# Aggregation of a graph layer unrolled, in steps of one row tile times 2048 columns

**Profile.** The page is one execution under the profiler, slowest core; times in us unless marked ns, Lnnn a source line. Parts: engine busy times, 40 slices in busy tenths (PEclk is TensorE's granted clock), DMA queues, the critical chain, the costliest instruction groups (busy, mean ns, idle before and its releaser), DMA issues.

```text
span 764.1 us, 11805 instructions
## 1 busy us (share of the span) xinstructions
PE 680.4 (89%) x3752; PEld 581.6 (76%) x3752; DVE 569.1 (74%) x973; ACT 499.9 (65%) x563; POOL 135.7 (18%) x279
## 2 busy tenths in 40 slices
PE   2058989879899798999999999999999999999997
PEld 1046868768687587777777888998799999998986
DVE  6839889879798897998989757788665555555553
ACT  3898899978899888899985326565543333333332
POOL 6120200202102002020011136644100000000000
PEclk9999999989999989999999999999999999999999
DMA  8997899978898897899957012235214242424220
GB/s 318 420 385 294 317 364 359 349 302 341 317 369 338 350 346 297 328 374 345 353 184 296 6 42 70 98 97 193 97 56 139 69 138 69 138 69 136 72 83 18
DMA packets 37504, 170.72 MB, mean 223 GB/s; under 512 B 3495, under 2 KB 23112, under 8 KB 23112
## 3 DMA queue, kind: packets, MB, share of 16 engines
q1 hardware_dynamic: 33416, 111.33, 38.4%
q0 software_dynamic: 4032, 58.72, 20.4%
HBM read 163.74 MB, written 6.29 MB: 223 GB/s over the span
## 4 chain that ended last, share of the span: by engine, by line
PE 53%; issue 20%; ACT 14%; DVE 6%; POOL 5%; DMA 1%; ACTq 1%; DVEq 1%; POOLq 0%; SPq 0%
PE ps L346 16%; PE ps L348 16%; PE ps L347 16%; ACT row L665 4%; PE ps L1464 4%; ACT ahi L674 3%; ACT row L659 3%; ACT gf L682 2%; DVE aggT L1060 1%; DVE mn L947 1%; POOL xc L612 1%; POOL pw L535 1%; ACT Ghi L685 1%; DVE cmp L898 1%; DMA xc<-in_x_dram 1%
## 5 line engine op out<-in xcount | busy, mean ns | idle before, releaser
L346 PE MATMUL ps<-ahi,Ghi 128*128 128x512 f32 x512 | 206.9, 404 | 59.8 <-DVE aggT L1060 31.8
L347 PE MATMUL ps<-alo,Ghi 128*128 128x512 f32 x512 | 204.8, 400 | 0.0
L348 PE MATMUL ps<-ahi,Glo 128*128 128x512 f32 x512 | 204.6, 400 | 0.0
L970 DVE TENSOR_TENSOR alo<-raw,ahi 128x1024 fp32r<-128x1024 f32 x128 | 153.8, 1225 | 36.4 <-ACT ahi L674 29.7
L346 PEld LDWEIGHTS ps<-ahi,Ghi 128*128 128x128 f32 x512 | 99.6, 194 | 87.3 <-issue 66.7
L674 ACT ACTIVATE ahi<-raw 128x1024 fp32r<-128x1024 f32 x128 | 130.8, 1050 | 47.1 <-PE ps L348 47.0
L659 ACT ACTIVATE row<-row 128x4096 f32<-128x4096 f32 x32 | 115.7, 3614 | 11.9 <-DMA row<-in_adj_dram 10.8
L348 PEld LDWEIGHTS ps<-ahi,Glo 128*128 128x128 f32 x512 | 99.4, 194 | 21.6
L347 PEld LDWEIGHTS ps<-alo,Ghi 128*128 128x128 f32 x512 | 99.6, 195 | 20.6
L853 ACT ACTIVATE PTh<-ps 128x512 fp32r<-128x512 f32 x64 | 38.2, 599 | 96.3 <-PE ps L1464 96.3
L665 ACT ACTIVATE row<-row,nboff 128x4096 f32<-128x4096 f32 (+1 forms) x32 | 91.3, 2854 | 13.3 <-POOL nboff L551 13.3
(11 more groups left out here) (154 smaller groups left out, 1101.1 us busy)
## 6 DMA issues: line engine op xcount, KB each, us to landing
raw<-in_adjT_dram SPq DMA_DIRECT2D x64, 1024.0 KB, 8.8
row<-in_adj_dram POOLq DMA_DIRECT2D x28, 2048.0 KB, 9.4
adjr<-in_adj_dram SPq DMA_DIRECT2D x16, 1024.0 KB, 5.2
row<-in_adj_dram SPq DMA_DIRECT2D x4, 2048.0 KB, 17.2
xg<-in_x_dram SPq DMA_DIRECT2D x16, 256.0 KB, 6.4
xc<-in_x_dram SPq DMA_DIRECT2D x8, 512.0 KB, 3.8
out_dram<-x SPq DMA_DIRECT2D x4, 512.0 KB, 2.8
x_scratch<-x SPq DMA_DIRECT2D x4, 512.0 KB, 5.0
```

The costliest lines, as they stand in the source:

```text
L346: e.matmul(o, lh, rh, start=first, stop=False)
L347: e.matmul(o, lh, rl, start=False, stop=False)
L348: return e.matmul(o, ll, rh, start=False, stop=last)
L970: dve.tensor_tensor(alo[c % 2][:, t, :], raw[c % 4][:, t, :], ahi[c % 2][:, t, :].bitcast(F32), ALU.subtract).then_inc(split_lo, 1)
```

**Timings so far.**

| | before |
|---|---|
| time, median of 3 runs | 765.25 us (763.91 to 767.57) |
| the profiled execution's time, and its span | 765.85 us, 764.1 us |
| TensorE matmul busy | 680.4 us (89%) |
| TensorE weight loads busy | 581.6 us (76%) |
| VectorE busy | 569.1 us (74%) |
| ScalarE busy | 499.9 us (65%) |
| GpSimd busy | 135.7 us (18%) |
| DMA | 170.72 MB, 223 GB/s over the span |

**Computes.**

```python
def _L0_gnn_ref(x, adj, W, b):
    deg = adj.sum(axis=1)
    dis = (deg + EPS) ** (-0.5)
    a_norm = dis[:, None] * adj * dis[None, :]
    h = a_norm @ x
    return h @ W.T + b

def _L1_gnn_ref(x, b, edge_encoding, ptr, Wq, bq, Wk, bk, Wv, bv):
    ...
    mask = graph_id[:, None] == graph_id[None, :]
    ...
    a = jnp.where(mask, query @ key.T * scale, 0.0)
    scores = (a + b + edge_encoding) * jnp.where(mask, 1.0, -1000000.0)
    softmax = jax.nn.softmax(scores, axis=-1) * mask
    return softmax @ value

h = jnp.maximum(_layernorm(x, axis=-1), 0.0)
x = x + _L0_gnn_ref(h, adj, L0_gnn_W, L0_gnn_b)
h = jnp.maximum(_layernorm(x, axis=-1), 0.0)
x = x + _L1_gnn_ref(h, adj, adj, L1_gnn_ptr, ...)
```

**Change tried.** The aggregation is unrolled into 64 sweeps. A sweep is one row tile times 2048 columns and fills all eight PSUM banks, 24 matmuls as before; the rows go in groups of 2, 2 and then 4, and a group's banks are added to `aggT` after its last sweep. The first two such sets are copied instead, and `aggT` is no longer zeroed. The last four row tiles go in eight sweeps of 512 columns. Low parts are written over the raw block, in six buffers, and `ahi` has three. GpSimd writes the high part of every odd sweep, and the low part of every eighth. The degree no longer is part of the feature scale of a group: it scales each row tile's features in the split, so a row tile waits for its own row alone; the two first rows are summed in halves. GpSimd makes the features, and VectorE the products for the exponentials. Row loads are issued by ScalarE, into three buffers instead of four. For 15 of the 16 upper row tiles the minimum and the exponentials leave the aggregation and are done in the attention stage, from a second load of 1 MB each. The loops of the attention stage are unrolled.

```diff
 KD = D // P
 TILES = N // P
-GRP = 4
+GRP = 2
 GROUPS = TILES // GRP
-CW = 512
+CW = 2048
 CHUNKS = N // CW
 STEPS = GROUPS * CHUNKS
-CT = CW // P
+QW = 512
+NQ = N // QW
+CT = QW // P
 HALF = N // 2
-HCH = CHUNKS // 2
+HCH = NQ // 2
 HT = TILES // 2
 BANKS = 8
 UB = 4
...
+GS = (2, 2, 4, 4, 4, 4, 4, 4, 4)
+XR = 4
+XGROUPS = TILES // XR
+SWEEPS = 2 * TILES
+TAIL = SWEEPS - NQ
+RING_A = 3
+RING_G = 8
+RAWS = 6
+ROWPOS = (0, 1, 3, 4, 7, 8, 9, 10, 12, 13) + tuple(2 * r - 5 for r in range(10, 24)) + (43, 45, 46, 48, 50, 51, 53, 54)
...
+EARLY = 15
...
+def hi_on_pool(w):
+    return w % 2 == 1
+
+
+def lo_on_pool(w):
+    return w % 8 == 5 and w < TAIL
...
-        raw = [sb(f"raw{i}", [P, GRP, CW], F32) for i in range(4)]
-        regS = cursor[0]
-        ahi = [sb(f"ahi{i}", [P, GRP, CW], F32R) for i in range(2)]
-        alo = [sb(f"alo{i}", [P, GRP, CW], F32R) for i in range(2)]
...
+        raw = [sb(f"raw{i}", [P, CW], F32) for i in range(RAWS)]
+        alo = [sb(f"alo{i}", [P, CW], F32R, regW + 4 * CW * i) for i in range(RAWS)]
+        ahi = [sb(f"ahi{i}", [P, CW], F32R) for i in range(RING_A)]
+        Ghi = sb("Ghi", [P, RING_G, D], F32R)
+        Glo = sb("Glo", [P, RING_G, D], F32R)
...
-        row = [sb(f"row{i}", [P, N], F32) for i in range(4)]
+        row = [sb(f"row{i}", [P, N], F32) for i in range(3)]
+        xg = [sb(f"xg{i}", [P, XR, D], F32) for i in range(2)]
+        gf = [sb(f"gf{i}", [P, D], F32) for i in range(2)]
...
+            def load_raw(w):
+                if w >= RAWS:
+                    sp.wait_ge(sweep_done, w - RAWS + 1)
+                if w < TAIL:
+                    r, sc = SWEEP[w][0], SWEEP[w][1]
+                    block_rows = (r // 2 * CHUNKS + sc) * P
+                    sp.dma_start(raw[w % RAWS][:, :], adjT[block_rows:block_rows + P, r % 2 * CW:r % 2 * CW + CW])\
+                      .then_inc(raw_loaded[w % RAWS], 16)
+                    return
+                c = w - TAIL
+                for h in range(2):
+                    block_rows = ((LAST_ROWS // 2 + h) * CHUNKS + c // 4) * P
+                    part = adjT[block_rows:block_rows + P, :].rearrange("p (b i) -> p b i", b=2)
+                    sp.dma_start(raw[w % RAWS][:, 2 * QW * h:2 * QW * h + 2 * QW].rearrange("p (b i) -> p b i", b=2),
+                                 part[:, :, QW * (c % 4):QW * (c % 4) + QW]).then_inc(raw_loaded[w % RAWS], 16)
+
...
+            def load_off(p):
+
+                if p >= 3:
+                    sp.wait_ge(offexp_done, p - 2)
+                sp.dma_start(offr[(p - 1) % 2][:, :], adj[upper_rows(p), 0:HALF]).then_inc(off_loaded[(p - 1) % 2], 16)
...
+            def features(r):
+
+                m, b = r // XR, r % XR
+                if r >= 2:
+                    pool.wait_ge(g_lo, r - 1)
+                pool.tensor_scalar(gf[r % 2][:, :], xg[m % 2][:, b, :], hs[m % 2][:, 0, b:b + 1],
+                                   hs[m % 2][:, 1, b:b + 1], ALU.mult, ALU.add).then_inc(gf_link, 1)
+                pool.wait_ge(gf_link, r + 1)
+                pool.tensor_scalar(gf[r % 2][:, :], gf[r % 2][:, :], 0.0, None, ALU.max).then_inc(gf_done, 1)
...
+            def split(w):
+
+                pool.wait_ge(raw_loaded[w % RAWS], raw_count(w))
+                if w >= RING_A:
+                    pool.wait_ge(sweep_done, w - RING_A + 1)
+                pool.tensor_copy(ahi[w % RING_A][:, :], raw[w % RAWS][:, :]).then_inc(hi_pool, 1)
+                if lo_on_pool(w):
+                    pool.wait_ge(hi_pool, hi_rank(w))
+                    pool.tensor_tensor(alo[w % RAWS][:, :], raw[w % RAWS][:, :], ahi[w % RING_A][:, :].bitcast(F32),
+                                       ALU.subtract).then_inc(lo_pool, 1)
...
-            def greatest_off(r, tile):
-
-                wait_alone(pool, mn_done, r + 1)
-                pool.tensor_tensor(nboff[:, bass.ds(tile, 1)], mn[:, bass.ds(tile, 1)], off1[:, :], ALU.mult)\
-                    .then_inc(nb_done, 1)
...
+                act.dma_start(row_of(r)[:, :], adj[rows_of(tile_of(r)), :])\
+                   .then_inc(row_loaded[2 if r % 2 else r // 2 % 2], 16)
...
-            def split(s, c, h):
-
-                act.wait_ge(raw_loaded[c % 4], s * 4 - (c % 4) * 4 + 16)
-                act.wait_ge(units, s * 3 + 2 * h + 1)
-                t = slice(2 * h, 2 * h + 2)
-                act.activation(ahi[c % 2][:, t, :], raw[c % 4][:, t, :], ACT.Copy).then_inc(split_hi, 1)
...
+            def split(w, part=slice(0, CW)):
+
+                act.wait_ge(raw_loaded[w % RAWS], raw_count(w))
+                if w >= RING_A:
+                    act.wait_ge(sweep_done, w - RING_A + 1)
+                act.activation(ahi[w % RING_A][:, part], raw[w % RAWS][:, part], ACT.Copy).then_inc(hi_act, 1)
...
+            def scaled(r):
+
+                act.wait_ge(dis_done, r + 1)
+                act.wait_ge(gf_done, r + 1)
+                if r >= RING_G:
+                    act.wait_ge(sweep_done, LAST_USE[r - RING_G] + 1)
+                act.activation(Ghi[:, r % RING_G, :], gf[r % 2][:, :], ACT.Copy, scale=dis[:, col(tile_of(r))])\
+                   .then_inc(g_hi, 1)
...
+                if w == 0:
+                    rowsum(0)
+                    for k in range(4):
+                        act.wait_ge(gid_full, k + 1)
+                        act.activation(gidrow[:, QW * k:QW * k + QW], ps[4 + k][:, :], ACT.Copy)\
+                           .then_inc(gid_copied_act, 1)
+                if w == 0:
+                    split(0, slice(0, HALF // 2))
+                    scaled(0)
+                    split(0, slice(HALF // 2, HALF))
+                elif w < SWEEPS and not hi_on_pool(w):
+                    split(w)
+                if w in LOAD_AT:
+                    load_row(LOAD_AT[w])
+                if w > 0 and w in ROW_AT:
+                    rowsum(ROW_AT[w])
+                if w > 2 and w - 1 in ROW_AT:
+                    scaled(ROW_AT[w - 1])
+                if w == 1:
...
+            def off_row(p):
+
+                t = HT + UPPER[p]
+                act.wait_ge(offnb_done, p)
+                part = offr[(p - 1) % 2][:, :]
+                act.activation(part, part, ACT.Exp, bias=nboff[:, col(t)], scale=-OFF, accum_out=zz[:, 1, col(t)])\
+                   .then_inc(offexp_done, 1)
...
-            def split(s, c, h):
-
-                dve.wait_ge(split_hi, s * 2 + h + 1)
-                t = slice(2 * h, 2 * h + 2)
-                dve.tensor_tensor(alo[c % 2][:, t, :], raw[c % 4][:, t, :], ahi[c % 2][:, t, :].bitcast(F32),
...
+            def split(w, part=slice(0, CW), n=0):
+
+                if hi_on_pool(w):
+                    dve.wait_ge(hi_pool, hi_rank(w))
+                else:
+                    dve.wait_ge(hi_act, n or hi_rank(w))
+                dve.tensor_tensor(alo[w % RAWS][:, part], raw[w % RAWS][:, part],
+                                  ahi[w % RING_A][:, part].bitcast(F32), ALU.subtract).then_inc(lo_dve, 1)
...
+            def gather(v):
+
+                r, sc, qi, first, last = SWEEP[v]
+                if not last:
+                    return
+                for j in range(8):
+                    if j == 7:
+                        dve.wait_ge(sweep_done, v + 1)
...
+                        dve.wait_ge(unit_done, unit_count(v, j))
+                    lo = CW * sc + QW * (j // 2)
+                    dst = aggT[:, j % 2, lo:lo + QW]
+                    if qi < 2:
+                        dve.tensor_copy(dst, ps[j][:, :]).then_inc(acc_done, 1)
+                    else:
+                        dve.tensor_tensor(dst, dst, ps[j][:, :], ALU.add).then_inc(acc_done, 1)
...
-                for c in range(CHUNKS):
-                    s = CHUNKS * g + c
-                    for h in range(2):
-                        pe.wait_ge(split_lo, s * 2 + h + 1)
...
+            def sweep(v):
+
+                r, sc, qi, first, last_row = SWEEP[v]
+                if sc == 0:
+                    pe.wait_ge(g_lo, r + 1)
+                for h in range(2):
+                    if v == 0:
+                        pe.wait_ge(lo_dve, h + 1)
+                    elif h == 0:
+                        wait_lo(pe, v)
+                    for cl in (2 * h, 2 * h + 1):
                         for k in range(KD):
-                            if h == 0:
-                                pe.wait_ge(acc_done, s * 2 + k + 1)
-                            for t in (2 * h, 2 * h + 1):
-                                last = mm3(pe, ps[UB + (2 * c + k) % UB][:, :],
-                                           Ghi[par][:, t, P * k:P * k + P], Glo[par][:, t, P * k:P * k + P],
-                                           ahi[c % 2][:, t, :], alo[c % 2][:, t, :], t == 0, t == GRP - 1)
-                            if h or k:
-                                last.then_inc(units, 1)
-                    if isinstance(g, int) and g == GROUPS - 1:
-                        if c == 3:
```

(99 more changed lines are left out.)

1005 lines of the change are left out of this document (527 added, 478 removed).

**Estimate beforehand.** TensorE, VectorE and DMA, all near 345 us, were taken to bound the aggregation: 20 + 352 + 25 waits + 7 small matmuls = 404 instead of 452 us. With 1 us for the last stage, 765 - 48 + 1 = 718 us, range 695 to 748.

**After the run.** Slower: a run takes 5.2% more time than it did.

The changed kernel takes 805.80 us (median of 4 runs, 803.81 to 807.59) against 765.53 us beside it: the ratio is 1.0524, with a 95% interval of 1.0488 to 1.0559. It is slower by 40 us; 718 us had been forecast, in a range of 695 to 748.

| | before | after | forecast |
|---|---|---|---|
| first aggregation matmul starts | 46.9 us | 17.8 us | 20 us |
| from the first to the end of the last | 405.4 us | 469.2 us | 384 us |
| from there to the end | 311.7 us | 316.7 us | +1 us |
| span of the profiled execution | 764.1 us | 803.7 us | |

The account below looks back on a forecast made before the run.

Parts of the forecast that it names:

- the steady part: Aggregation loop: TensorE, VectorE and DMA each need near 345 us; last matmul at 404 instead of 452 us, 48 us saved.
- The idle term: Aggregation loop: 25 us allowed for waits, beside 7 us for the small matmuls in between.
- 0.26 us per matmul: Old aggregation loop: 192 matmuls in 50 us, a slow pace; 0.229 us each was expected in the new loop.
- Less work on ScalarE: Aggregation loop: ScalarE falls from near full to some 260 us.
- all that is not low parts, gathers or minima: VectorE in the aggregation loop: some 30 us of other work, within a total of about 340 us.
- The start: Before the first aggregation matmul: one row needed instead of four, so it starts near 20 us instead of 47, 27 us gone.
- GpSimd as the danger: Aggregation loop: 6 us GpSimd copies slow VectorE's subtractions, sweeps stretch to 7 us, kernel takes 790 us; slower had chance 0.08.
- The last stage: After aggregation: 15 x (2.28 + 1.99) us of work on half-idle VectorE and ScalarE, charged at 1 us.

Follow-up runs that it names:

- run 19: No run number: 19 is us of idle time; that run is the changed kernel with row work on 64 columns and without ScalarE's 29 row loads, 740.62 us.

**Why the prediction was wrong.**

**The main cause.** TensorE runs dry in the new loop: from its first aggregation matmul to the end of the last it idles 81.8 us, against 31.8 before, and behind its longer stops it runs at a lower granted clock, so it is also busy 387.4 instead of 373.6 us for the same 1,592 instructions. Together the stretch grew by 63.8 us, from 405.4 to 469.2; this eats the 29 us of the earlier start and leaves 35, and the last stage adds 5. The forecast had the stretch at 384. It is the new loop itself, more than the row work beside it, that does this: with the row work (sums, minima and exponentials) cut to 64 columns in both kernels, the new stretch was still 57.6 us longer than the old.

**The step that failed** is the sum of the steady part. It took the work of TensorE, VectorE and DMA, found all near 345 us, and added 25 us for waits. The work was counted well enough (VectorE 355 instead of 340, ScalarE 251 instead of 260), and no engine is full: the busiest of those that feed TensorE, VectorE, has work in 76% of the stretch. But an engine that works in order is only as early as the latest thing in its queue. In a sweep the high part, the low part, the row's sum and degree, the scaled features and, at the end of a set (the sweeps that share the eight banks), the gather of the banks into `aggT` are passed between ScalarE, GpSimd and VectorE several times, and TensorE has at most two sweeps in hand (2 x 24 matmuls at 0.227 us, 10.9 us). The idle term was 82 us and not 25, and a clock term was missing: at the full clock the same 1,592 instructions take 359.2 us, as the old loop with its row work cut to 64 columns shows, and the new loop needs 387.4. 57 us of idle time and 28 of clock make the 85 by which the stretch missed 384. One reading under that sum was uneven too: the old loop's 0.26 us per matmul was taken over the whole 50 us, idle time included, and the 0.229 that was to replace it over busy time alone. On busy time alone the old loop has 0.236 (45.3 us for 192), so what it lost was mostly waits, the term that was then set at 25 us for the new loop without a reason given.

**Less work on ScalarE**, which the forecast counted on (from near full to some 260 us), came and did not help: it lost 86 us of work, and the stretch grew. The engine that stood next to TensorE's limit before, VectorE (347 of 405 us), got no relief. In the stretch its minima fell from 94 to 75 us and its low parts from some 151 to 134, but the gathers rose from 81 to 88 and the scaled low parts of the features from 9 to 22, and mask, products and the low parts of the weights, some of them held up by GpSimd, took the rest. The forecast had 30 us for all that is not low parts, gathers or minima; it was 57.

**Row work is a cost of both loops, not the difference.** Row sums, minima and exponentials on 64 columns took the changed kernel to 757.6 us and the kernel before to 714.6 (one execution of each; the gains are 48 and 52 us). With this cut the new stretch was still 57.6 us longer (419.7 against 362.1), almost the 63.8 of the whole kernels. Taking the row loads away as well left 403.9 us: late rows are worth some 16 to 21 us (without the loads alone, 785.2 us). The remaining 42 us belong to the sweeps and what feeds them: 25 us of idle time and 16 of lower clock (375.6 us busy, not 359.2). In that run 19 of 28 us of idle time are put down to the gather of eight banks at the end of a set; the one that was followed stands behind the next low part in VectorE's queue, which waits for GpSimd's high part, which stands behind features and degree. But most of the idle time falls early: 17.4 us before 132 us, mainly in the sets of only two rows, and 6.7 in the tail, while between 132 and 359 us an end of a set costs 1.1 us or nothing. So in that run filling all eight banks was cheap once the parts came in time.

**Single parts of the change are not it.** With the high and low parts taken off GpSimd the kernel took 804.8 us, with four high buffers 802.5, with a fourth row buffer 802.7, against 805.8. Only the order in GpSimd's queue, its high part ahead of features and degree, gave something: 798.7 us. The stops stayed where they were or moved to another wait.

**The start** was right: the first aggregation matmul at 17.8 us (20 forecast, 46.9 before), because the degree now scales each row tile's features by itself. **GpSimd as the danger** was the wrong rival: its copy of 2048 columns takes 1.90 us, where 6 was inferred from a subtraction of 1024 columns with two inputs. **The last stage** took 5.0 us more, not 1: 316.7 instead of 311.7 us. VectorE has 31 us and ScalarE 30 us more work there, and TensorE stands 11.4 instead of 9.3 us; the other 3 us are busy time of the same 2,121 instructions (305.3 instead of 302.4 us), and where they come from was not followed.

**What stays open.** The 42 us of the bare sweeps were not divided by an edit. The timeline shows the gather behind the low part; a kernel with the gather ahead of it, with the features made a set earlier, or with a first set of four rows instead of two, was not tried.

**What to carry to other kernels.**

When the busy sums of several in-order engines all come near the floor of the one that counts, their sum says little: write down, for one period, the order in each queue and every wait that crosses queues, and look for work that a stage needs now but that stands behind work waiting for something else. More buffers alone do not mend such an order; here a fourth high buffer gave at most some 3 us. PSUM that is filled whole and emptied at once leaves TensorE no bank to go on with when the gather is late. A cut that is made in both kernels (here the row work) tells in one run what belongs to the work and what to the order.

**What the runs showed of the hardware.**

**A stop costs more than its length.** These two windows of the changed kernel begin with the end of the stop of 19.0 us at 141 us, and 5 us later (window and length in us, then busy us and instructions of TensorE, its weight loads, VectorE, ScalarE and GpSimd, then granted clock, DMA share and GB/s):

```profile
141.00:146.00 5.00, 4.58 (x11) 3.61 (x12) 5.00 (x3) 0.40 (x2) 4.84 (x6) 0.50 0.24 98
146.00:151.00 5.00, 5.00 (x22) 4.06 (x21) 3.52 (x6) 4.60 (x3) 1.77 (x1) 0.92 0.12 21
```

After the idle time the granted clock is 0.50, that is 1.2 of 2.4 GHz, and matmuls start 0.43 us apart, not 0.23. The same follows the stop of only 4.7 us that ends at 424 us: clock 0.50 and 14 instructions in the next 6 us. In the changed kernel it followed all eleven stops of TensorE of 1.9 us and more inside the stretch and none of the five of 1.6 us and less; but in the sweeps without row work and row loads one of 3.3 us had no such effect, so the length of a stop alone does not decide it. Over the stretch it makes 28 us. The Trainium skill, "TensorE: Matmul & The Clock Gate", "What's actually happening", has the same two levels, and that activity releases the throttle; this trace agrees. The same section says that for modelling the ramp, of which it speaks for the first matmuls of a kernel, is under 1% of a typical span; here the lower clock comes back after stop upon stop, and its 28 of 803.7 us are 3.5%, so for this kernel the measurement decides.

**GpSimd and VectorE hold each other up on some instructions.** In the changed kernel GpSimd's first feature instruction takes 0.56 us where VectorE has no operation on two tiles under way, and 2.67 where it runs beside a low part; and VectorE's scaled low part of 256 columns, mostly 0.48 us, takes 4.72 us beside GpSimd's low part, whose end at 252.76 us lies close to its own, 253.05:

```profile
24.49 2.67 POOL L670 TENSOR_SCALAR gf<-xg,hs 128x256 f32<-128x256 f32 x1
...
24.52 2.29 DVE L1012 TENSOR_TENSOR alo<-raw,ahi 128x2048 fp32r<-128x2048 f32 x1 [3.27 <-POOL ahi L693]
...
156.02 0.56 POOL L670 TENSOR_SCALAR gf<-xg,hs 128x256 f32<-128x256 f32 x1
...
246.34 6.42 POOL L696 TENSOR_TENSOR alo<-raw,ahi 128x2048 fp32r<-128x2048 f32 x1
...
248.33 4.72 DVE L1018 SCALAR_TENSOR_TENSOR Glo<-gf,dis,Ghi 128x256 fp32r<-128x256 f32 x1
```

The Trainium skill, "SBUF — State Buffer", "SBUF: two separate sides", says that a VectorE instruction with two SBUF inputs and a GpSimd instruction that reads SBUF exclude each other for the whole instruction; these lines agree. Copies on GpSimd beside VectorE's minima, which have one input, kept their 1.9 and 2.28 us. That it makes the kernel slow is not borne out: that first feature instruction takes 1.72 us on average over the stretch, but with nothing but features and degrees left on GpSimd it took 0.57, so that its collisions were gone, and the kernel took 804.8 us, no faster (ScalarE and VectorE had the parts to make in its place).
